# First layer norm's normalisation on ScalarE for seven of eight chunks

### What does this kernel compute?

```python
def _layernorm(x, axis=-1, eps=1e-05):
    m = jnp.mean(x, axis=axis, keepdims=True)
    v = jnp.var(x, axis=axis, keepdims=True)
    return (x - m) / jnp.sqrt(v + eps)

# linear attention, x is (2, 2048, 256), 16 heads of 16
q = _apply_rope(q, cos, sin)
k = _apply_rope(k, cos, sin)
q_feat = jax.nn.elu(q * SCALE) + 1.0
k_feat = jax.nn.elu(k) + 1.0
kv = jnp.einsum('bhtd,bhtv->bhdv', k_feat, v)
k_sum = k_feat.sum(axis=2)
denom = jnp.maximum(jnp.einsum('bhtd,bhd->bht', q_feat, k_sum), 1e-06)
out = jnp.einsum('bhtd,bhdv->bhtv', q_feat, kv) / denom[..., None]
...
h = _layernorm(x, axis=-1) * (1 + ca) + sa
x = x + ga * _L0_attn_ref(h, L0_attn_W_qkv, L0_attn_W_out)
h = _layernorm(x, axis=-1) * (1 + cb) + sb
# one expert of eight for each batch, chosen by the mean of h
x = x + gb * _L0_ffn_ref(h, L0_ffn_Wr, L0_ffn_br, L0_ffn_W1, L0_ffn_b1, L0_ffn_W2, L0_ffn_b2)
return x
```

### Which lines change?

The normalisation of the first layer norm moves to ScalarE for every chunk except (0,0). ScalarE gets five more calls of `normalise_first`: (0,1) right after the first modulation; chunk 2 of each batch ahead of the key exponential of chunk 0; chunk 3 of each batch behind the query exponential of chunk 0 and ahead of the key exponential of chunk 1. VectorE loses the same five, and GpSimd computes the two extra small operations for each of the five. The wait for the kT products of the batch before now counts the two parts of chunk 3.

```diff
--- before.py
+++ after.py
@@ -47,7 +47,7 @@
 W_LEAD = 4
 W_EARLY = NF * (NC - 1) // NC
 LEAD = 3
-ON_ACT = [(b, c) for b in range(1, B) for c in (0, 1)]
+ON_ACT = [(b, c) for b in range(B) for c in range(NC)][1:]
 EARLY = [(b, 0) for b in range(1, B)]
 TURN2 = (4, 6, 8, 10)
 LAG2 = 4
@@ -515,7 +515,7 @@
 
                 act_e.wait_ge(s_nmr, 2 * ON_ACT.index((b, c)) + 2)
                 if b >= 1:
-                    act_e.wait_ge(s_G, (b - 1) * KP + c + 1)
+                    act_e.wait_ge(s_G, (b - 1) * KP + c + len(K_PARTS[c]))
                 act_e.wait_ge(s_xh[0], b * NC + c)
                 for r in range(TPC):
                     last = act_e.activation(xhat[c][:, r, 0:D], xres[:, b, TPC * c + r, :], ACT.Identity,
@@ -599,16 +599,21 @@
                                  bias=b1c[:, b, f:f + 1]).then_inc(s_act, 1)
 
             modulate(0, 0, 0)
+            normalise_first(0, 1)
             mod_row(B - 1)
             for b in range(B):
 
                 for c in range(NC):
                     if c + 1 < NC and (b, c) not in EARLY:
                         modulate(0, b, c + 1)
+                    if c == 0:
+                        normalise_first(b, 2)
                     if b >= 1 and c == 1:
                         normalise(b - 1, 2)
                     if c >= 1:
                         q_exp(b, c - 1)
+                    if c == 1:
+                        normalise_first(b, 3)
                     if b >= 1 and c == 1:
                         modulate(1, b - 1, 2)
                     if (b, c) == (0, 0):
@@ -878,7 +883,6 @@
             mod_columns(0)
             norm_stats(0, 0, 1)
             h_low()
-            normalise(0, 1)
             gates(B - 1)
             norm_stats(0, 0, 2)
             dve.wait_ge(s_ini, 1)
@@ -892,25 +896,18 @@
                     if b >= 1 and c == 1:
                         norm_stats(0, b, NC - 1)
                         norm_stats(1, b - 1, NC - 1)
-                    if c == 1:
-                        normalise(b, NC - 1)
                     if c >= 1:
                         q_feature(b, c - 1)
                     if c == NC - 1 and b == 0:
                         mod_columns(1)
                     if c == NC - 1:
                         k_feature(b, c)
-                    if (b, c) == (0, 0):
-                        normalise(b, 2)
                     if (b, c) == (B - 1, NC - 1):
                         h2_split(0)
                     else:
                         q_products(b, c)
-                    if c == 0:
-                        if b == 0:
-                            gates(0)
-                        else:
-                            normalise(b, 2)
+                    if (b, c) == (0, 0):
+                        gates(0)
                     if c == 2 and b >= 1:
                         route_mean(b - 1)
                     if c == 2 and b + 1 < B:
```

### What did one profiled run look like?

One profiled execution on the slowest core, in us unless ns is written; L12 is line 12 of the kernel. 1 busy time (PEld: TensorE's weight loads), 2 busy tenths in 40 slices (PEclk: granted clock), 3 DMA queues, 4 the chain that ended last, 5 costly groups with the idle time before them and its releaser, 6 DMA issues.

```text
span 370.6 us, 5629 instructions
## 1 busy us (share of the span) xinstructions
PE 338.5 (91%) x2152; PEld 302.0 (81%) x2152; DVE 280.8 (76%) x445; ACT 158.0 (43%) x262; POOL 174.9 (47%) x169
## 2 busy tenths in 40 slices
PE   2898779889898978899998999999999999999996
PEld 2687659688887866689897988998999899899986
DVE  4699989778879985779899995465887697454442
ACT  1337164436766866337638632223452222222220
POOL 2335669533876875627999920002794370000000
PEclk9999989989999989999999999999999999999999
DMA  8980100000000000600000005310100101010011
GB/s 280 379 290 0 57 2 0 1 2 1 3 0 2 0 0 2 241 2 0 3 1 2 0 2 183 116 57 2 57 2 6 52 2 57 2 57 2 0 59 57
DMA packets 14621, 18.31 MB, mean 49 GB/s; under 512 B 1539, under 2 KB 12675, under 8 KB 14595
## 3 DMA queue, kind: packets, MB, share of 16 engines
q1 hardware_dynamic: 13522, 15.86, 12.8%
q10 hardware_dynamic: 1072, 2.10, 1.6%
HBM read 13.76 MB, written 4.19 MB: 48 GB/s over the span
## 4 chain that ended last, share of the span: by engine, by line
PE 51%; DVE 25%; POOL 11%; issue 7%; ACT 4%; DMA 2%; ACTq 0%; DVEq 0%
PE psT L1019 20%; PE psQ L1019 14%; PE psK L1019 10%; DVE xhat L713 6%; DVE a L847 2%; PE psK L1131 2%; POOL hlo L379 2%; POOL tk L390 2%; DVE uq L724 2%; DMA tq<-wqk 2%; DVE stats L701 2%; POOL tq L384 2%; POOL tk L391 1%; DVE qf L729 1%; DVE xres L820 1%
## 5 line engine op out<-in xcount | busy, mean ns | idle before, releaser
L598 ACT ACTIVATE act<-psT,b1c 128x512 f32<-128x512 f32 x64 | 43.9, 687 | 112.2 <-PE psT L1019 81.5
L847 DVE CAST a_late<-act 128x512 fp32r<-128x512 f32 x32 | 16.9, 528 | 31.8 <-ACT act L598 31.8
L402 POOL TENSOR_TENSOR w1split<-rawcat,w1split 128x256 fp32r<-128x256 f32 x16 | 15.8, 995 | 45.8 <-ACT w1split L582 45.8
L847 DVE CAST a<-act 128x512 fp32r<-128x512 f32 x32 | 22.6, 706 | 17.9 <-ACT act L598 17.8
L1019 PE MATMUL psT<-h2hi_even,w1split 128*128 128x512 f32 x128 | 35.4, 398 | 0.8 <-DVE h2lo_even L835 0.8
L1019 PE MATMUL psT<-h2hi_odd,w1split 128*128 128x512 f32 x128 | 35.2, 397 | 0.0
L849 DVE TENSOR_TENSOR a<-act,a 128x512 fp32r<-128x512 f32 x32 | 34.2, 1069 | 1.1
L1116 PE MATMUL psG<-xhat,kf 128*128 128x257 f32 x128 | 29.7, 384 | 2.8 <-DVE kf L751 2.4
L1116 PEld LDWEIGHTS psG<-xhat,kf 128*128 128x128 f32 x128 | 23.8, 189 | 8.3 <-issue 2.6
L849 DVE TENSOR_TENSOR a_late<-act,a_late 128x512 fp32r<-128x512 f32 x32 | 28.6, 894 | 1.1
L421 POOL TENSOR_TENSOR xres<-xres,gb_b 128x1024 f32<-128x1024 f32 x8 | 21.0, 2662 | 8.9 <-DVE gb_b L841 8.9
(11 more groups left out here) (183 smaller groups left out, 928.6 us busy)
## 6 DMA issues: line engine op xcount, KB each, us to landing
rawcat<-w SPq DMA_DIRECT2D x4, 1024.0 KB, 6.0
xres<-x SPq DMA_DIRECT2D x7, 512.0 KB, 9.8
out<-xres SPq DMA_DIRECT2D x7, 512.0 KB, 2.9
rq<-ropeq SPq DMA_DIRECT2D x4, 512.0 KB, 10.2
rawcat<-wmod ACTq DMA_DIRECT2D x1, 1024.0 KB, 9.5
xres<-x ACTq DMA_DIRECT2D x1, 512.0 KB, 3.5
rawcat<-wmod SPq DMA_DIRECT2D x1, 512.0 KB, 5.7
tq<-wqk ACTq DMA_DIRECT2D x1, 512.0 KB, 6.8
```

The costliest lines, as they stand in the source:

```text
L402: pool.tensor_tensor(w1split[:, f, 1, :, :], w1raw[:, :, at], w1split[:, f, 0, :, :].bitcast(F32), ALU.subtract).then_inc(s_w1, 1)
L598: act_e.activation(act[t % 2][:], psT[:, t % 2, :], ACT.Relu, bias=b1c[:, b, f:f + 1]).then_inc(s_act, 1)
L847: dve.tensor_copy(ahi[t % RING], act[t % 2][:]).then_inc(s_ahi, 1)
```

### How fast was the old version?

| | before |
|---|---|
| time, median of three runs | 372.67 us (372.38 to 374.28) |
| profiled execution, first to last instruction (its span; the time of that execution itself is not listed) | 370.6 us |
| TensorE matmul busy | 338.5 us (91%) |
| VectorE busy | 280.8 us (76%) |
| ScalarE busy | 158.0 us (43%) |
| GpSimd busy | 174.9 us (47%) |
| mean granted TensorE clock | 0.986 of full speed |

### Did it help?

Change in run time: -0.89%.

The changed kernel takes 369.3 us (median of 16 executions), the kernel before 373.45 us (16). The ratio is 0.9911 with a 95% interval of 0.9889 to 0.9933, so it is faster by 0.9%, about 3.3 us. Four of the 16 executions of the kernel before (378.1 to 379.7 us) fell in a slower state and are not in the ratio, so the medians lie further apart, by 4.15 us. The two profiled executions, both at a mean granted TensorE clock of 0.986, have spans of 366.8 and 370.6 us: 3.8 us. Executions of the changed kernel spread from 368.1 to 372.7 us, and the recorded clock falls with that: 0.986 at a span of 366.2 us, 0.971 at 370.6.

What follows compares the result with a forecast made beforehand. Until about 175 us a ring of engines, not TensorE, was taken to set the pace, with VectorE's normalisations on the chain of waits. First batch 5.5 us plus second batch 1 us made 6.5 us, giving 366.2 us, within 362 to 371.

Steps and rivals of the forecast that it cites:

- a ring of engines: Until about 175 us: VectorE's rope products, GpSimd's sums, ScalarE's exponentials and VectorE's features set the pace, not TensorE.
- The first kT product: First batch: it began at 37.61 us behind the first key feature and should begin some 2.2 us earlier.
- the key product of chunk 2: First batch: it waited for GpSimd until 42.94 us and should begin about 3.2 us earlier.
- A further 2.5 us: To the end of the first batch: without the 4.53 us normalisation the next query products come earlier, another 2.5 us allowed.
- The sum for the first batch: First batch: about 5.5 us gained in all, until TensorE's own products stop the gain.
- handed through to the end: From 175 us on: TensorE is full and passes on the gain made earlier.
- Chunk 2's normalisation: Second batch: ahead of the key exponential at 114.49 us, delays it some 2 us; VectorE is free sooner; net about nothing.
- Chunk 3 was to give 1 us net: Second batch: frees 3.31 us of VectorE, of which perhaps 1 us survives the longer queue on ScalarE.
- The other side: ScalarE's in-order queue: normalisations cost 2.1 us at four of five places, VectorE's freed time becomes waits; about 381 us; slower 0.08.
- ScalarE had the room: First batch: ScalarE can take the new work, having stood idle 7.70 us before the exponential at 45.52 us.

### Why the direction was right and the size too large

**The main cause.** The kernel became faster because VectorE's normalisations of the first batch left its queue, which brought 4.80 us by the end of that batch's key and query work; 1.61 us of this was lost again because TensorE's clock fell to half behind the following idle time. In the profiles TensorE's first denominator product (query features times key sums, behind the last key feature of the batch) begins 4.80 us earlier (71.07 against 75.87 us) and its third only 3.18 us earlier (81.63 against 84.81): the same products took 10.56 us instead of 8.94. With spare TensorE products, whose results nothing uses, in the idle time ahead of it, the stretch took 7.37 us in the changed kernel and 7.36 in the kernel before, at a granted clock of 1.00 in both. So 3.19 us of the changed kernel's stretch was clock, and 1.58 us of the old one's; the difference, 1.61 us, is what was given back. With the first batch's three normalisations moved alone, the stretch was again 10.56 us and the kernel had a ratio of 0.9927 (0.9902 to 0.9952) to the one before.

**What bounds the key and query work: right.** The prediction said that a ring of engines, and not TensorE, sets the pace until about 175 us, with VectorE's normalisations on the chain of waits. Up to the first denominator product that holds; what lies behind it follows below. The first kT product was to begin 2.2 us earlier and began 2.50 us earlier (35.11 us); the key product of chunk 2 was to come 3.2 us earlier and came 2.43 us earlier (40.51 us). A further 2.5 us was allowed to the end of the first batch, and the lead grew by 2.4, to 4.80 us. The sum for the first batch, 5.5 us, was 0.7 us too large.

**Why 10.8 us of VectorE's time gave only 4.8.** The three normalisations took 1.37, 4.87 and 4.53 us on the chain, for the same four operations: the long ones ran beside GpSimd's subtractions and key sums, the short one while GpSimd stood idle. With them gone, VectorE's next operation meets GpSimd instead. In the timeline of the changed kernel:

```profile
38.10 2.35 POOL L379 TENSOR_TENSOR hlo<-hfull,hhi 128x1024 fp32r<-128x1024 f32 x1
...
38.38 3.15 DVE L734 SCALAR_TENSOR_TENSOR qf<-uq,tq 128x1024 f32<-128x1024 f32 x1
40.41 2.27 POOL L390 TENSOR_TENSOR tk<-tk,uk 128x512 f32<-128x512 f32 x1
```

The query feature takes 3.15 us, where it took 1.21 in the kernel before (at 45.88, with GpSimd idle), and GpSimd's key sum behind it takes 2.27 us where it took 1.34. The chain of waits of the changed kernel at that place runs through GpSimd and ScalarE:

```profile
38.15 2.30 POOL hlo L379
40.45 2.23 POOL tk L390
42.68 1.26 POOL tk L391
...
43.97 0.60 ACT uk L552
```

From here on the lead is that of GpSimd's queue: ScalarE's key exponential at 43.97 us is 1.55 us early, where the key product at 40.51 had been 2.43 us early. That the waiting moved from the normalisation to the feature and the key sum is read from the two traces; no run took the overlap away by itself. The Trainium skill (SBUF — State Buffer, sections "Who interferes with whom" and "Summary: rules for kernel authors") says that a VectorE instruction with two SBUF inputs contends with a GpSimd instruction that reads SBUF, and that the later one is held up for the whole of the other. The trace agrees: the feature, with two such inputs, began at 38.38 us, the subtraction ended at 40.45, and 2.07 us of waiting plus its own 1.21 come close to 3.15.

**TensorE's clock: the step that failed.** The prediction took it that TensorE does not set the pace before about 175 us and that what the first batch gains is handed through to the end, and had no term for the clock. But from the first denominator product on, from 75.87 to 87.27 us in the kernel before and from 71.07 to 84.09 in the changed one, the chain of waits runs over TensorE's products alone, so there its clock counts in full. Its value is the 1.61 us above, a quarter of the 6.5 us forecast. The kernel before had already a granted clock of 0.66 and 0.92 in 76 to 84 us, in the rows of its trace, after 2.85 us of idle time. What should have been asked is how busy TensorE still is when it gets its work earlier: in the 8 us from 64 to 72 us of the kernel before it was busy for 7.51 us, and in 60 to 68 us of the changed kernel, about the same place in the work, for 6.20. No run changed this alone, so why the fall became longer is argued and not shown.

The mean clock is 0.986 in both kernels all the same, because the kernel before also had 0.72 in 50 to 56 us, where the changed one has 1.00. That fall is not seen to have cost time: from 49.66 us to the first denominator product the chain of waits runs over GpSimd, ScalarE and VectorE.

The Trainium skill (TensorE: Matmul & The Clock Gate, section "What's actually happening") has it that the lower of two clocks is the default and that activity lifts it. The trace agrees, with 0.50 and 1.00 as its two levels and a stretch that grew shorter when nothing but spare products was added.

**The second batch: right in kind, small in size.** Chunk 2's normalisation was to hold up the key exponential by some 2 us. Counted from the batch's first key product, the exponential begins 16.14 us later instead of 14.17, so 1.97 us later. Chunk 3 was to give 1 us net. Both together gave 0.57 us: from the first key product to the routing score 45.77 us instead of 46.34. With these two moved alone the stretch took 45.71 us, with the first batch's alone 46.37; with spare products 46.38 in the kernel before and 45.78 in the changed one.

**The sum.** Forecast 5.5 + 1.0 = 6.5 us. Measured in the profiles 4.80 + 0.57 - 1.61 = 3.76, against 3.8 between the spans. Of the 2.7 us that are missing 1.6 are the clock, 0.7 the first batch and 0.4 the second. The time forecast, 366.2 us, was too low; the 369.3 us measured lies in the range of 362 to 371, and faster was the likeliest outcome.

**The other side** was that ScalarE's longer queue would make the kernel slower, 381 us. In the second batch ScalarE's new work did cost nearly what VectorE's freed time gave, but not more: 0.57 us were left. In the first batch ScalarE had the room, as forecast: of 7.70 us of idle time ahead of one key exponential 3.71 were left.

### What carries over to other kernels?

An operation that takes three times its own time on the chain is mostly waiting; ask which operation of the same queue will do that waiting once it is gone, before counting its whole time as gain. When TensorE gets its work earlier but not more of it, look for the stretch that follows its idle time and read the granted clock there, before and after: a gain upstream can come back as slower products downstream. A few spare products in such a gap tell clock from waiting; here seventeen of them brought the span of the profiled execution from 366.8 to 364.0 us.

### What did the runs show of the hardware?

The granted clock does not only follow the gap itself. With eight spare products in the 2.85 us gap and four in the one before, the clock of the changed kernel still fell to 0.72 and 0.85 in 72 to 80 us (1.00 in the kernel before with eight), and only seventeen kept it at 1.00. In the run with these twelve, 160 to 170 us had a clock of 0.66, where the same kernel without spare products had 1.00, and five of six executions were no faster than without. Whether the spare products brought this fall about was not settled.

A fall costs time only where TensorE's products are on the chain of waits. The changed kernel had a clock of 0.83 in 140 to 150 us, behind its routing score, where the chain runs over VectorE, GpSimd and ScalarE, and the kernel before had 1.00 in the same work: both took 223.9 us from the score to the end. With the fall to 0.66 in 160 to 170 us, in the run with twelve spare products, where the chain runs over TensorE's products, it was 226.9.
